# The opening of a fused cross-attention and expert block: low parts of the first weights split between two engines, second moments moved

**Profile.** One profiled execution on the slowest core, in us unless ns is written; L12 is line 12 of the kernel. 1 busy time (PEld: TensorE's weight loads), 2 busy tenths in 40 slices (PEclk: granted clock), 3 DMA queues, 4 the chain that ended last, 5 costly groups with the idle time before them and its releaser, 6 DMA issues.

```text
span 1180.2 us, 22173 instructions
## 1 busy us (share of the span) xinstructions
PE 1156.9 (98%) x7604; PEld 951.5 (81%) x7604; DVE 891.1 (76%) x1693; ACT 439.0 (37%) x692; POOL 468.6 (40%) x278
## 2 busy tenths in 40 slices
PE   5999999999999999999999999999999999999998
PEld 4788888888888888888888888888888888887787
DVE  7878778777778777778778777777777777688763
ACT  4543334333333434354443434243433334532220
POOL 5552535344344424376354424253443434421000
PEclk9999999999999999999999999999999999999999
DMA  8421222222222222222212222222222222110011
GB/s 252 155 68 33 74 57 56 55 69 54 70 55 53 58 51 70 67 83 77 74 41 54 58 51 70 56 71 58 56 54 68 55 70 55 44 40 4 36 38 70
DMA packets 157018, 76.05 MB, mean 64 GB/s; under 512 B 140080, under 2 KB 140208, under 8 KB 156848
## 3 DMA queue, kind: packets, MB, share of 16 engines
q1 hardware_dynamic: 121152, 68.84, 20.6%
q10 hardware_dynamic: 35056, 4.55, 2.3%
q0 software_dynamic: 768, 2.10, 0.6%
HBM read 55.69 MB, written 4.19 MB: 51 GB/s over the span
## 4 chain that ended last, share of the span: by engine, by line
PE 87%; DVE 4%; SPq 3%; POOL 2%; issue 2%; ACT 1%; DMA 1%; ACTq 0%; DVEq 0%; POOLq 0%
PE proj_ps L1244 15%; PE proj_ps L1246 14%; PE proj_ps L1245 14%; PE y_ps L1244 10%; PE y_ps L1245 10%; PE y_ps L1246 10%; PE soft_ps L1436 5%; PE attn_ps L1517 5%; SPq L384 1%; SPq L357 1%; PE attn_ps L1260 1%; POOL swapped L532 1%; DMA resid<-x_dram 1%; DVE stats L860 1%; POOL c_lo L494 0%
## 5 line engine op out<-in xcount | busy, mean ns | idle before, releaser
L532 POOL TENSOR_TENSOR swapped<-swapped,sin_t 128x512 f32<-128x512 f32 x160 | 234.5, 1466 | 528.5 <-ACT swapped L672 528.4
L1244 PE MATMUL proj_ps<-x_hi,wq_hi 128*128 128x512 f32 x512 | 207.4, 405 | 0.6 <-issue 0.3
L1244 PE MATMUL y_ps<-wo_hi,o_hi 128*128 128x512 f32 x512 | 200.4, 391 | 0.2 <-DVE resid L958 0.2
L1246 PE MATMUL proj_ps<-x_hi,wq_lo 128*128 128x512 f32 x512 | 200.3, 391 | 0.0
L1245 PE MATMUL proj_ps<-x_lo,wq_hi 128*128 128x512 f32 x512 | 199.5, 390 | 0.0
L1246 PE MATMUL y_ps<-wo_hi,o_lo 128*128 128x512 f32 x512 | 199.3, 389 | 0.0
L1245 PE MATMUL y_ps<-wo_lo,o_hi 128*128 128x512 f32 x512 | 199.2, 389 | 0.0
L787 ACT CAST o_hi<-attn_ps 128x512 fp32r<-128x512 f32 x128 | 68.7, 589 | 296.5 <-PE attn_ps L1517 296.5
L958 DVE SCALAR_TENSOR_TENSOR resid<-y_ps,gate_gain,resid 128x512 f32<-128x512 f32 x128 | 95.3, 745 | 73.3 <-PE y_ps L1246 73.3
L671 ACT COPY swapped<-proj_ps 64x512 f32<-64x512 f32 x160 | 93.4, 584 | 140.5 <-PE proj_ps L1246 136.4
L925 DVE TENSOR_TENSOR q_rot<-proj_ps,swapped 128x512 f32<-128x512 f32 x128 | 88.4, 690 | 43.9 <-DVE proj_ps L909 25.0
(11 more groups left out here) (140 smaller groups left out, 1853.8 us busy)
## 6 DMA issues: line engine op xcount, KB each, us to landing
raw<-wo_dram SPq DMA_DIRECT2D x32, 512.0 KB, 3.4
raw<-wq_dram SPq DMA_DIRECT2D x30, 512.0 KB, 3.3
raw<-wkv_dram SPq DMA_DIRECT2D x15, 512.0 KB, 3.4
v_tok<-straight SPq DMA_DIRECT2D x372, 16.0 KB
prob_t<-straight SPq DMA_DIRECT2D x336, 16.0 KB, 1.8
raw<-ctx_t_dram SPq DMA_DIRECT2D x8, 512.0 KB, 6.3
out_dram<-q_rot SPq DMA_DIRECT2D x16, 256.0 KB, 2.0
prob_t<-straight ACTq DMA_DIRECT2D x240, 16.0 KB, 1.9
```

The costliest lines, as they stand in the source:

```text
L532: nc.gpsimd.tensor_tensor(swapped[:, u % 2, :], swapped[:, u % 2, :], sin_t[:, g * GROUP:(g + 1) * GROUP], ALU.mult).then_inc(sin_done, 1)
L1244: nc.tensor.matmul(ps, l_hi, r_hi, start=begin and i == 0, stop=False)
L1246: done = nc.tensor.matmul(ps, l_lo, r_hi, start=False, stop=end and i == len(parts) - 1)
```

**Old kernel.**

| | before |
|---|---|
| median of 3 runs | 1180.81 us (1180.74 to 1182.27) |
| the profiled execution's own time | 1182.11 us |
| its span | 1180.2 us |
| TensorE (PE) busy | 1156.9 us, 98% |
| VectorE (DVE) busy | 891.1 us, 76% |
| GpSimd (POOL) busy | 468.6 us, 40% |
| ScalarE (ACT) busy | 439.0 us, 37% |
| TensorE's matmuls begin | 13.96 us |

**Computes.**

```python
# x, context: 32 sequences x 64 tokens x 512; 32 query heads, 8 key/value heads of 128
q = layernorm(x) @ Wq;  k = ctx @ Wk;  v = ctx @ Wv
q = q * cos[pos] + rotate_half(q) * sin[pos]     # k in the same way
scores = where(mask == 0, -1e9, q @ k.T / sqrt(128))
x = x + tanh(g_xattn) * ((softmax(scores) @ v) @ Wo)
# gated mixture of 64 rank-8 experts, top 16
h = layernorm(x)
gate = softmax over the 16 largest of (h @ Wr.T) @ keys.T, else 0
x = x + tanh(g_ffn) * 2 * (((h @ A.T) * gate) @ B.T)
```

**Change tried.**

- The low part of the first key and value weights was one GpSimd subtraction (128x1024) between the two rounds of gathers. Now VectorE makes the keys' half (128x512) behind the first moments, under a semaphore of its own, and GpSimd makes the values' half behind the second round of gathers.
- The second round of gathers lands in `q_rot`, not in `raw`, so the first rotated query is stored only when TensorE has turned these rows (`trig_turned`).
- On VectorE, the moments of the second group of tokens and the first mask's bias go behind the rotation of both queries; two normalisations and the second bias go into the first tick, behind the shift of its softmax. GpSimd's second inverse root goes behind its rotation products.
- On ScalarE the swap of Q0a goes ahead of the cast of the second query weights. The last two mask loads wait for the two low parts, no longer for the turned tables.

```diff
@@ -154,6 +154,7 @@
 
         wkv_hi_ready = sem("wkv_hi_ready")
         wkv_lo_ready = sem("wkv_lo_ready")
+        first_keys_ready = sem("first_keys_ready")
         wq_hi_ready = [sem("wq_hi_ready0"), sem("wq_hi_ready1")]
         wq_lo_ready = [sem("wq_lo_ready0"), sem("wq_lo_ready1")]
         wo_hi_ready = [sem("wo_hi_ready0"), sem("wo_hi_ready1")]
@@ -231,6 +232,7 @@
         k_rot_v, prob_t_v = k_rot[:, :], prob_t[:, :]
         v_tok_v = v_tok[:, :, :].rearrange("p t d -> p (t d)")
         straight_v = straight[:, :, :].rearrange("p s n -> p (s n)")
+        q_rot_v = q_rot[:, :, :].rearrange("p s n -> p (s n)")
 
 
         piece_raw = [[raw[:, 1, :], raw[:, 2, :], raw[:, 1, :], raw[:, 2, :]]] + [
@@ -242,7 +244,7 @@
         first_wq = [k_rot_v, v_tok_v]
 
 
-        trig_place = [[straight_v, raw[:, 0, :]], [raw[:, 2, :], raw[:, 2, :]]]
+        trig_place = [[straight_v, q_rot_v], [raw[:, 2, :], raw[:, 2, :]]]
         trig_ps = [[(y_ps[0], y_ps[1])] * 2, [(attn_ps[0], attn_ps[1])] * 2]
 
         attn_v = [a[:, :].rearrange("p (t h q) -> p t h q", t=GT, h=2) for a in attn_ps]
@@ -467,7 +469,9 @@
             load_piece(0, 2)
             sp.wait_ge(piece_lo_ready, 2)
             load_piece(0, 3)
-            sp.wait_ge(trig_turned, GROUPS)
+
+            sp.wait_ge(wkv_lo_ready, 1)
+            sp.wait_ge(first_keys_ready, 1)
             for part in range(GROUPS, HALVES * GROUPS):
                 load_mask(part)
             sp.wait_ge(bias_ready, HALVES * GROUPS)
@@ -495,6 +499,10 @@
 
             def wkv_part(n):
                 weights_lo(flat(wkv_lo), raw[:, 0, :], flat(wkv_hi), wkv_hi_ready, wkv_lo_ready, n)
+
+            def first_context_part(kv, ready):
+                weights_lo(flat3(wkv_lo[:, kv]), raw[:, 0, kv * EC * D:(kv + 1) * EC * D], flat3(wkv_hi[:, kv]),
+                           wkv_hi_ready, ready, 1)
 
             def wq_part(pair, n):
                 weights_lo(flat3(wq_lo[:, pair]), raw[:, 1 + pair, :], flat3(wq_hi[:, pair]),
@@ -582,14 +590,14 @@
             pool.wait_ge(pos_step, POS_STEPS)
             gather(0, 0)
             inverse_root(0)
-            wkv_part(1)
-            pool.wait_ge(wkv_lo_ready, 1)
             gather(0, 1)
+
+            first_context_part(1, wkv_lo_ready)
             pool.wait_ge(trig_ready, 2)
             times_sin("K0", 0, opening=True)
-            inverse_root(1)
             times_sin("Q0a", 0, opening=True)
             times_sin("Q0b", 0, opening=True)
+            inverse_root(1)
             pool.wait_ge(trig_ready, 4)
             for half in range(HALVES):
                 if half == 1:
@@ -806,8 +814,8 @@
             turned_hi(0, 3)
             fill_tables(0, 0)
             swap("K0", 0, opening=True)
+            swap("Q0a", 0, opening=True)
             weights_hi(flat3(wq_hi[:, 1]), first_wq[1], wq_landed[1], wq_hi_ready[1], 1)
-            swap("Q0a", 0, opening=True)
             swap("Q0b", 0, opening=True)
             fill_tables(0, 1)
             u, _, _ = place("V0", True)
@@ -1051,6 +1059,10 @@
                     dve.wait_ge(max_done, tick0 + (s + 1))
                     nc.vector.tensor_tensor(soft[:, :, :], soft[:, :, :], per_row(row_max[:, :], S),
                                             ALU.subtract).then_inc(shift_done, 1)
+                    if start and s == 0:
+                        normalise(1, 0)
+                        normalise(1, 1)
+                        make_bias(1)
                     if s > 0:
                         outputs_lo(it, s - 1)
                     elif not start:
@@ -1134,6 +1146,9 @@
             nc.vector.tensor_scalar(pos_u[:, :], pos_f[:, :], 0.0, float(MAX_POS - 1), ALU.max, ALU.min).then_inc(pos_step, 1)
             group_stats(0)
             moments(0)
+            dve.wait_ge(wkv_hi_ready, 1)
+            nc.vector.tensor_tensor(flat3(wkv_lo[:, 0]), raw[:, 0, 0:EC * D], flat3(wkv_hi[:, 0]).bitcast(F32),
+                                    ALU.subtract).then_inc(first_keys_ready, 1)
             dve.wait_ge(tanh_ready, 1)
             nc.vector.tensor_scalar(gate_gain[:, 2:3], gate_gain[:, 1:2], FFN_SCALE, None, ALU.mult).then_inc(gain_ready, 1)
             normalise(0, 0)
@@ -1150,23 +1165,22 @@
             nc.vector.tensor_tensor(flat3(wq_lo[:, 0]), first_wq[0], flat3(wq_hi[:, 0]).bitcast(F32),
                                     ALU.subtract).then_inc(wq_lo_ready[0], 1)
             group_stats(1)
-            moments(1)
             dve.wait_ge(trig_ready, 2)
             times_cos("K0", 0, opening=True)
             dve.wait_ge(wq_lo_ready[0], 1)
             add_rotated("K0", 0, opening=True)
-            make_bias(0)
             times_cos("Q0a", 0, opening=True)
-            add_rotated("Q0a", 0, opening=True)
             dve.wait_ge(wq_hi_ready[1], 1)
             nc.vector.tensor_tensor(flat3(wq_lo[:, 1]), first_wq[1], flat3(wq_hi[:, 1]).bitcast(F32),
                                     ALU.subtract).then_inc(wq_lo_ready[1], 1)
+
+            dve.wait_ge(trig_turned, GROUPS)
+            add_rotated("Q0a", 0, opening=True)
             times_cos("Q0b", 0, opening=True)
             add_rotated("Q0b", 0, opening=True)
-            normalise(1, 0)
-            normalise(1, 1)
-            make_bias(1)
-            dve.wait_ge(bias_ready, GROUPS)
+            make_bias(0)
+            moments(1)
+            dve.wait_ge(bias_ready, 1)
             dve.wait_ge(trig_ready, 4)
             for half in range(HALVES):
                 if half == 1:
@@ -1287,7 +1301,10 @@
             def project_context(name, it, half, fresh=False, opening=False, aside={}):
                 u, _, g = place(name, opening)
                 pe.wait_ge(wkv_hi_ready, it + 1)
-                pe.wait_ge(wkv_lo_ready, it + 1)
+                if opening and name == "K0":
+                    pe.wait_ge(first_keys_ready, 1)
+                else:
+                    pe.wait_ge(wkv_lo_ready, it + 1)
                 bank_free(u, it, opening)
                 kv = "KV".index(name[0])
                 cols = slice(g * GROUP, (g + 1) * GROUP)
```

**Estimate beforehand.** After its opening the kernel was taken as bound by TensorE, busy 98% of the span. Gain: 3.1 - 0.5 + 0.3 = 2.9 us, less 0.2 for slips: 2.7 us, or 1178.1 us, range 1176.6 to 1180.2.

**Outcome.** The edit hardly moved the run time (+0.3%).

| | before | after |
|---|---|---|
| median | 1181.24 us (1180.63 to 1182.33, 13 runs) | 1184.86 us (1182.12 to 1188.81, 13 runs) |
| ratio to before | | 1.003 (95% interval 1.0022 to 1.0038) |
| the profiled execution | 1182.11 us, span 1180.2 us | 1184.86 us, span 1182.9 us |
| mean granted TensorE clock in it | 1.000 | 0.997 |

What follows compares the result with a forecast made beforehand.

Steps and rivals of the forecast that it cites:

- first effect: In the opening, the first two normalised tiles take 1.0 us, not 3.03, beside gathers; TensorE starts 1.7 us earlier.
- the 0.5 us allowed: In the opening, VectorE's keys' half of the low part may hold up the root by up to 0.5 us.
- second effect: Before the first scores, TensorE's 1.43 us idle for the rotated query goes: 1.7 + 1.4 = 3.1 us at the scores.
- The feared wait for the second tables' transposes: The query's sum waits for these transposes; if they or their gathers come late, the kernel ends near 1183 us.
- The normalisations and the bias in the first tick: Two normalisations and a bias between shift and row sum cost about 0.5 us of VectorE's path to the next scores.
- The 0.3 us back from a shorter stall: On VectorE's path to the next scores, a shorter stall later returns 0.3 us.
- a saving in the opening arrives whole at the end: After the opening TensorE's matmuls follow without a gap, so bringing its opening work forward should save as much at the end.

**Why the prediction was wrong.**

The main cause: VectorE's last two mask biases came to lie beside GpSimd's two context subtractions, and while a GpSimd subtraction runs such a bias does not. They took 4.87 us in place of 0.75. With one wait added, which lets GpSimd begin those subtractions only behind the biases, the changed kernel went from 1184.86 to 1180.47 us. With one wait that pushes the biases into the subtractions and nothing else changed, the kernel before went from 1181.6 to 1188.15 us; 1.59 us of this was the wait itself.

- **The mechanism of the first effect was right, its size slightly off.** The argument was that the first two normalised tiles (3.03 us) waited for GpSimd's subtraction, and that gathers in its place would free them. They took 1.00 us, and TensorE started 1.40 us earlier, where 1.7 was forecast. The root took 1.43 us for 1.05 beside VectorE's new half-split (0.68 us), within the 0.5 us allowed; so the tiles began 0.62 us later than before, 0.38 of it by the root and the rest by later statistics. The Trainium skill, SBUF — State Buffer, section "SBUF: two separate sides", calls the port pair that VectorE and GpSimd share an exclusive lock, held for a whole instruction; the trace agrees, in that VectorE's instruction ends right behind GpSimd's (before the change the first tile ended at 13.81 us, the subtraction at 13.53).
- **The second effect was right.** TensorE's gap of 1.43 us ahead of the first scores went, and the scores came 2.84 us earlier, against the 3.1 forecast. The feared wait for the second tables' transposes, the way in which the prediction let the kernel turn out slower, cost nothing at the scores; that it gave 1183 us for that case, not far from what was measured, is luck.
- **The normalisations and the bias in the first tick** were to cost 0.5 us: from the shift's end to the row sum it was 1.16 us after (33.89 to 35.05) and 0.70 before, so 0.46. **The 0.3 us back from a shorter stall failed.** The normalisations did shorten (1.39 to 0.99 us), but the same sine product of GpSimd now met the multiplication by the reciprocals, 1.74 us for 0.69. The sum came out 1.05 us worse there and the second scores led by 1.72 us, not 2.9.
- **The step that failed outright was that a saving in the opening arrives whole at the end.** It treated all that follows as one block that shifts, since TensorE's matmuls were said to follow each other without a gap. In the first tick they did not even before the change: TensorE waited 0.37 us for VectorE's rotated query ahead of the second scores, and 1.41 us after. ScalarE and GpSimd followed TensorE, 2.8 us earlier (subtractions at 43.93, not 46.70), but VectorE came only 1.7 us earlier (biases at 44.23, not 45.95). Before, the biases had ended at the very instant at which the subtractions began, 46.70: a margin of zero, plain in the timelines. With 1.05 us lost on VectorE the order turned. With the first half of the change alone (low parts split, gathers and mask loads moved, but moments, biases and normalisations left in place), both moved by 0.6 us in its profile, the biases took 0.75 us, and the kernel ran in 1180.52 us, so the collision came with the reordering. Only from the third scores on did a lead or a lag arrive at the end: in each of the six kernels that were traced beside the kernel before it changed by 0.4 to 0.6 us from there.
- **From 4.1 us on VectorE to 4.9 on TensorE.** From the second scores to the third the changed kernel takes 21.68 us, and 16.76 with the one wait. TensorE's last value projection before the third scores started 13.37 us behind the second scores (56.54 - 43.17), for 10.00 with the wait (52.95 - 42.95): 3.4 us of waiting for VectorE. It is less than the 4.1 us that the biases lost, because in the changed kernel the subtractions were over when the shift of the softmax came (0.69 us, for 1.55 beside them with the one wait); the multiplication by the reciprocals then fell beside a sine product (1.72 us for 0.75). From there to the first output product, the same twelve matmuls, it took 4.41 us (60.95 - 56.54) for 2.86: 1.55 us, because the clock was at 1.2 GHz behind the gaps. The rival, that the clock is the whole cause, falls: 3.4 us of the 4.9 are waiting, and the two of the thirteen executions that kept a mean granted clock of 1.000 still took 1182.66 and 1183.21 us, over 2 us more than the median with the one wait. In the traced execution the clock is a third of the loss, and it fell behind the waits; that the waits made it fall is not shown, since behind almost the same gaps (0.83 and 0.77 us) it stayed full in the kernel whose first sine product waited for the probabilities.
- **The range and the spread.** A race with no margin would explain a part of the spread of 6.7 us, and each loosening narrows or shifts it: with GpSimd's first sine product of the tick put behind the probabilities only one of the two biases was caught, they took 2.95 us, and the median was 1182.05 us with a spread of 4.1; with this wait and the one that holds the subtractions behind the biases it was 1180.03 us with a spread of 2.0. Another part goes with the clock: the seven executions with a mean granted clock of 0.997 took 1183.80 to 1188.81 us, and with the subtractions' wait alone the one execution at 0.998 took 1184.98 us, the other nine, at 1.000, at most 1182.62. How often each order occurs in the changed kernel was not counted.
- **What stays open.** Even with both waits the kernel is 1.6 us faster than before (ratio 0.9988, 0.9978 to 0.9997), not 2.7. About 0.5 us is the sine product's stall, which only moved to the normalisations. In the traced executions the rest is there (1179.33 us against 1182.11); the medians are closer because executions of one kernel differ by 2 us and more, and what makes them differ is not known.

**What to carry to other kernels.**

When a change brings several engines forward by different amounts, list what of each will now run beside what of the others, and give every pair that cannot run together a margin, or an explicit wait in the order that is wanted. A short operation that must not be caught behind two long ones is worth a wait on the long ones' side: it delayed them by 0.9 us here and saved 4.4. A stall removed at one spot is gone only if GpSimd has nothing to hold up at the next: the same sine product stalled, in turn, a multiplication and two normalisations.

**What the runs showed of the hardware.**

- Two VectorE operations queued against two GpSimd operations with no pause between them are each held for about one of GpSimd's: the biases took 2.34 and 2.61 us beside subtractions of 2.4 us each, and 0.42 alone. By these times one bias got in where one subtraction ended, and the second waited for the next end.
- Which VectorE operations are held depends on their form. Beside GpSimd's products and subtractions, tensor-with-scalar operations on SBUF (normalisation, bias) and tensor-with-tensor operations with both inputs in SBUF were stretched: the multiplication by the reciprocals 1.74 us for 0.69, the shift of the softmax 1.55 us for 0.69 (at 46.24 in the kernel with one wait), and a weights' low part 2.05 us (at 19.00, beside GpSimd's 18.64 to 19.96) for 1.22. Those that read one input from PSUM were not: in the kernel with one wait, beside the subtractions from 44.84 to 50.05, the mask addition took 0.69 us and two low parts of the attention output 1.27 us, as elsewhere; nor were the row maximum (0.69) and the row sum (0.67). The Trainium skill, SBUF — State Buffer, section "Who interferes with whom", states the same division, by two SBUF inputs or a two-port mode.
- A gap of 1.41 us ahead of the second scores was followed by half clock in the changed kernel (their 32 matmuls took 1.85 us for 1.15) and by full clock in the kernel with one wait; gaps of 0.87 and 0.77 us by half clock in the changed kernel, and of 0.83 and 0.77 us at the same place by full clock in the kernel whose sine product waited for the probabilities. One and the same stretch of work can be granted either.
